# Graph network on one core: TensorE's edge program as a loop over six batches, with addresses lowered ahead of the waits

### What does this kernel compute?

```python
# graph convolution ("degree stage"): sum the scaled rows of the sources
h = X * norm_src
agg = jax.ops.segment_sum(h[src], dst, num_segments=N)
...
# two message-passing layers
m = jnp.concatenate([h[row], h[col]], axis=-1)
m = jax.nn.relu(m @ msg_W1[l].T + msg_b1[l])
m = m @ msg_W2[l].T + msg_b2[l]
agg = jax.ops.segment_sum(m, col, num_segments=h.shape[0])
```

### What was edited?

The plan packs each word with the awaited count in its low seven bits and the places above it. TensorE's program runs its first six batches written out, then a loop with six batches in its body over the rest, then the remainder written out; batch numbers inside the loop are registers, so the columns of the spread and five of the counts to wait for are worked out in registers. Each batch lowers its addresses ahead of its waits, on TensorE and, in `chain`, on VectorE, where the load of the places also moves ahead. In a layer, the sum of batch i - 2 now comes before the combine of batch i. A layer's one-hot ring has three buffers instead of four.

```diff
--- before
+++ after
@@ -685,13 +685,13 @@
                 of = lambda k, j: ik(k).rearrange("o (b j) -> o b j", j=4)[:, :, j]
                 table = m.steps[:].rearrange("o (b k) -> o b k", k=2)
 
-                def pack(to, bits, fields):
+                def pack(to, bits, fields, first):
                     link(nc.vector.tensor_copy(to, fields[0]))
                     for k, field in enumerate(fields[1:]):
-                        link(nc.vector.scalar_tensor_tensor(out=to, in0=field, scalar=bits * (k + 1), in1=to, op0=ALU.logical_shift_left, op1=ALU.bitwise_or))
-
-                pack(table[:, :, 0], 6, [of(2, j) for j in range(4)] + [of(7, 3)])
-                pack(table[:, :, 1], 5, [of(3, j) for j in range(4)] + [of(8, 3)])
+                        link(nc.vector.scalar_tensor_tensor(out=to, in0=field, scalar=first + bits * k, in1=to, op0=ALU.logical_shift_left, op1=ALU.bitwise_or))
+
+                pack(table[:, :, 0], 6, [of(7, 3)] + [of(2, j) for j in range(4)], 7)
+                pack(table[:, :, 1], 5, [of(8, 3)] + [of(3, j) for j in range(4)], 7)
                 nc.vector.tensor_copy(m.slots[:, 0:NB], table[:, :, 1])
                 link(nc.vector.tensor_scalar(tf[:, 2, :], sen_row[0:1, 1:1 + TP].rearrange("o (c j) -> o c j", j=4)[:, :, 3], 1.0, None, ALU.add))
                 link(nc.vector.tensor_copy(ends[:, 0, 0:NCHUNK], tf[:, 2, :]))
...
@@ -740,7 +740,6 @@
     F = P + 1 if degrees else P
     AW = W if degrees else P
     AR = 2 if degrees else 3
-    HR = 3 if degrees else 4
     where = (lambda j: (j // 2) * 512 + (j % 2) * W) if degrees else (lambda j: j * P)
     with ExitStack() as ctx:
         sem = lambda n: m.semaphore(nc, n)
@@ -832,12 +831,15 @@
                                             m.drel[:, 4 * i:4 * i + 4].unsqueeze(2).to_broadcast([P, 4, P]), ALU.is_equal).then_inc(s_hot, 1)
 
                 def chain(i):
+                    if i % 8 == 0:
+                        slots[0] = load(mybir.EngineType.DVE, m.slots[0:1, i:i + 8])
+                    place = [acc[:, bass.ds(slots[0][i % 8] // (1 << (7 + 5 * j)) % 32 * AW, F)] for j in range(4)]
+                    for at in place:
+                        nc.vector.lower_ap(at)
                     dve.wait_ge(s_seg, i + 1)
                     for j in range(4):
                         s = 4 * i + j
-                        if s % 32 == 0:
-                            slots[0] = load(mybir.EngineType.DVE, m.slots[0:1, i:i + 8])
-                        to = acc[:, bass.ds(slots[0][i % 8] // (1 << (5 * j)) % 32 * AW, F)]
+                        to = place[j]
                         if s >= 1:
                             dve.wait_ge(s_chain, s)
                         nc.vector.scalar_tensor_tensor(out=to, in0=to, scalar=m.keep[:, s:s + 1], in1=ps_a[:, i % AR, where(j):where(j) + F],
@@ -882,74 +884,95 @@
 
             @block.tensor
             def _(pe):
-                def spread(i):
-                    if i >= 2:
+                word = {}
+
+                def fetch(i, b):
+                    if b % 2 == 0:
+                        word[0] = load(mybir.EngineType.PE, m.steps[0:1, bass.ds(2 * i, 4)])
+
+                def due(b):
+                    return [nc.tensor.compute_val(word[0][b % 2 * 2 + k] & 127) for k in range(2)]
+
+                def row(b, j):
+                    return ring[:, bass.ds(word[0][b % 2 * 2] // (1 << (7 + 6 * j)) % 64 * W, F)]
+
+                def slot(b, j):
+                    return ring[:, bass.ds(word[0][b % 2 * 2 + 1] // (1 << (7 + 5 * j)) % 32 * P + RE * W, P)]
+
+                def addressed(aps):
+                    for at in aps:
+                        nc.tensor.lower_ap(at)
+                    return aps
+
+                def started(i, at):
+                    return not isinstance(i, int) or i >= at
+
+                def spread(i, b):
+                    if started(i, 2):
                         pe.wait_ge(s_turned, 2 * i - 2)
                     for j in range(4):
-                        s = 4 * i + j
-                        last = nc.tensor.matmul(ps_d[:, i % 2, j * P:(j + 1) * P], m.drel[:, s:s + 1].to_broadcast([P, P]), m.ident_h[:],
+                        last = nc.tensor.matmul(ps_d[:, b % 2, j * P:(j + 1) * P], m.drel[:, bass.ds(4 * i + j, 1)].to_broadcast([P, P]), m.ident_h[:],
                                                 start=True, stop=True)
                     last.then_inc(s_drow, 1)
 
-                regs = {}
-
-                def fetch(i):
-                    regs[0] = load(mybir.EngineType.PE, m.steps[0:1, 2 * i:2 * i + 4])
-
-                def arrived(i):
-                    pe.wait_ge(s_prow, (regs[0][i % 2 * 2] >> 24) & 127)
-                    pe.wait_ge(s_n, (regs[0][i % 2 * 2 + 1] >> 20) & 127)
-
-                def row(i, j):
-                    return ring[:, bass.ds(regs[0][i % 2 * 2] // (1 << (6 * j)) % 64 * W, F)]
-
-                def combine(i):
+                def combine(i, b):
+                    landed = due(b)
+                    rows, slots = addressed([row(b, j) for j in range(4)]), addressed([slot(b, j) for j in range(4)])
                     pe.wait_ge(s_turned, 2 * i + 2)
-                    if i >= 3:
-                        pe.wait_ge(s_msg, i - 2)
-                    arrived(i)
+                    pe.wait_ge(s_prow, landed[0])
+                    pe.wait_ge(s_n, landed[1])
                     for j in range(4):
-                        to = ps_m[:, i % 3, j * P:(j + 1) * P]
-                        nc.tensor.matmul(to, m.ident[:], row(i, j), start=True, stop=False)
-                        last = nc.tensor.matmul(to, turned[:, i % 3, j * P:(j + 1) * P], ring[:, bass.ds(regs[0][i % 2 * 2 + 1] // (1 << (5 * j)) % 32 * P + RE * W, P)],
-                                                start=False, stop=True)
+                        to = ps_m[:, b % 3, j * P:(j + 1) * P]
+                        nc.tensor.matmul(to, m.ident[:], rows[j], start=True, stop=False)
+                        last = nc.tensor.matmul(to, turned[:, b % 3, j * P:(j + 1) * P], slots[j], start=False, stop=True)
                     last.then_inc(s_pq, 1)
-                    if i % 2 == 1 and i + 1 < NB:
-                        fetch(i + 1)
-
-                def segment(i):
+
+                def segment(i, b):
                     pe.wait_ge(s_hot, i + 1)
-                    if not degrees:
-                        pe.wait_ge(s_msg, i + 1)
-                    if i >= AR:
-                        pe.wait_ge(s_chain, 4 * (i - AR) + 4)
+                    pe.wait_ge(s_msg, i + 1)
+                    if started(i, 3):
+                        pe.wait_ge(s_chain, 4 * i - 8)
+                    for j in range(4):
+                        last = nc.tensor.matmul(ps_a[:, b % 3, j * P:(j + 1) * P], msg[:, b % 3, j * P:(j + 1) * P], onehot[:, b % 3, j, :], start=True, stop=True)
+                    last.then_inc(s_seg, 1)
+
+                def sum_rows(i, b):
+                    fetch(i, b)
+                    landed, rows = due(b), addressed([row(b, j) for j in range(4)])
+                    pe.wait_ge(s_hot, i + 1)
+                    if started(i, 2):
+                        pe.wait_ge(s_chain, 4 * i - 4)
+                    pe.wait_ge(s_prow, landed[0])
+                    pe.wait_ge(s_n, landed[1])
+                    for j in range(4):
+                        last = nc.tensor.matmul(ps_a[:, b % 2, where(j):where(j) + F], onehot[:, b % 3, j, :], rows[j], start=True, stop=True)
+                    last.then_inc(s_seg, 1)
+
+                def batch(i, b):
                     if degrees:
-                        arrived(i)
-                    for j in range(4):
-                        to = ps_a[:, i % AR, where(j):where(j) + F]
-                        if degrees:
-                            last = nc.tensor.matmul(to, onehot[:, i % HR, j, :], row(i, j), start=True, stop=True)
-                        else:
-                            last = nc.tensor.matmul(to, msg[:, i % 3, j * P:(j + 1) * P], onehot[:, i % HR, j, :], start=True, stop=True)
-                    last.then_inc(s_seg, 1)
-                    if degrees and i % 2 == 1 and i + 1 < NB:
-                        fetch(i + 1)
-
-                fetch(0)
-                if degrees:
-                    for i in range(NB):
-                        segment(i)
-                else:
-                    spread(0)
-                    spread(1)
-                    for i in range(NB + 2):
-                        if i + 2 < NB:
-                            spread(i + 2)
-                        if i < NB:
-                            combine(i)
-                        if i >= 2:
-                            segment(i - 2)
-
+                        sum_rows(i, b)
+                        return
+                    static = isinstance(i, int)
+                    if not static or i + 2 < NB:
+                        spread(i + 2, b + 2)
```

(20 more changed lines are left out.)

### Where does the old version spend its time?

One profiled execution on the slowest core, in us unless ns is written; L12 is line 12 of the kernel. 1 busy time (PEld: TensorE's weight loads), 2 busy tenths in 40 slices (PEclk: granted clock), 3 DMA queues, 4 the chain that ended last, 5 costly groups with the idle time before them and its releaser, 6 DMA issues. The chain is left out here.

```text
span 4328.1 us, 95501 instructions
## 1 busy us (share of the span) xinstructions
PE 3216.0 (74%) x24127; PEld 2788.6 (64%) x24127; DVE 3108.3 (72%) x9942; ACT 2637.7 (61%) x5982; POOL 1770.0 (41%) x1683
## 2 busy tenths in 40 slices
PE   2566630357776997777779999898887899996665
PEld 2433310246665555666669999887776899995555
DVE  6599944345556998999836666699994566667998
ACT  1478700357775445777646666566664566666999
POOL 0000000577750002444477776044446777712332
PEclk9999965565556998999999999999998999998999
DMA  0000029223333776999823444388873344436776
GB/s 5 2 1 1 1 89 355 88 79 103 114 106 135 258 258 238 343 332 331 312 67 109 138 151 152 118 283 278 277 269 113 94 130 148 155 119 214 266 267 215
DMA packets 394271, 726.32 MB, mean 168 GB/s; under 512 B 59549, under 2 KB 61725, under 8 KB 393965
## 3 DMA queue, kind: packets, MB, share of 16 engines
q1 hardware_dynamic: 313996, 568.22, 38.4%
q0 software_dynamic: 37632, 77.15, 6.5%
q10 hardware_dynamic: 42336, 77.09, 4.6%
HBM read 387.53 MB, written 334.68 MB: 167 GB/s over the span
## 5 line engine op out<-in xcount | busy, mean ns | idle before, releaser
L843 DVE SCALAR_TENSOR_TENSOR edges_acc<-edges_acc,keep,edges_ps_a 128x128 f32 (+1 forms) x2352 | 818.6, 348 | 803.0 <-DVE edges_acc L843 459.4
L812 POOL DMA_INDIRECT edges_ring<-table_p,esrc x784 | 818.8, 1044 | 268.2 <-issue 210.0
L913 PE MATMUL edges_ps_m<-edges_ring,ident 128*128 x3136 | 637.1, 285 | 78.2 <-POOLq L801 77.7
L1242 ACT ACTIVATE nodes_z<-nodes_y,nodes_shift,nodes_rstd 128x128 f32<-128x128 f32 x1176 | 487.6, 494 | 261.6 <-DVE nodes_shift L1373 261.0
L931 PE MATMUL edges_ps_a<-edges_ring,edges_onehot 128*128 x1568 | 379.1, 419 | 360.2 <-POOLq L801 241.6
L914 PE MATMUL edges_ps_m<-edges_ring,edges_turned 128*128 x3136 | 613.7, 278 | 0.0
L1201 POOL TENSOR_TENSOR nodes_extra<-ub,deg 128x512 f32<-128x512 f32 x196 | 203.7, 1039 | 977.7 <-POOLq L1443 528.4
L931 PEld LDWEIGHTS edges_ps_a<-edges_ring,edges_onehot 128*128 128x128 f32 x1568 | 328.9, 311 | 410.3 <-issue 410.2
L913 PEld LDWEIGHTS edges_ps_m<-edges_ring,ident 128*128 128x128 f32 x3136 | 482.2, 194 | 86.2 <-issue 86.0
L812 POOL DMA_INDIRECT edges_ring<-table_h,esrc x392 | 370.1, 944 | 357.7 <-DVE edges_ring L823 238.6
L860 ACT ACTIVATE edges_onehot<-iota,minus_drel 128x128 f32<-128x128 f16 x784 | 249.9, 389 | 422.3 <-PEq L1443 237.8
(11 more groups left out here) (287 smaller groups left out, 6749.9 us busy)
## 6 DMA issues: line engine op xcount, KB each, us to landing
table_q<-nodes_q_out ACTq DMA_DIRECT2D x196, 256.0 KB, 3.1
table_p<-nodes_p_out SPq DMA_DIRECT2D x196, 256.0 KB
table_b<-nodes_b_out SPq DMA_DIRECT2D x196, 256.0 KB, 2.4
edges_ring<-table_q SPq DMA_DIRECT2D x196, 256.0 KB
table_t<-edges_acc SPq DMA_DIRECT2D x196, 256.0 KB
nodes_in_a<-table_t SPq DMA_DIRECT2D x196, 256.0 KB
nodes_in_c<-table_b SPq DMA_DIRECT2D x196, 256.0 KB, 3.3
table_s<-edges_acc SPq DMA_DIRECT2D x98, 264.0 KB
```

Source lines behind the costliest of these rows:

```text
L812: nc.gpsimd.indirect_dma_start(out=ring[:, e % RE * W:e % RE * W + P], out_offset=None, in_=table[:, :], in_offset=bass.IndirectOffsetOnAx ...
L843: nc.vector.scalar_tensor_tensor(out=to, in0=to, scalar=m.keep[:, s:s + 1], in1=ps_a[:, i % AR, where(j):where(j) + F], op0=ALU.mult, op1= ...
L913: nc.tensor.matmul(to, m.ident[:], row(i, j), start=True, stop=False)
L1242: nc.scalar.activation(dst[:, b, j * D:(j + 1) * D], src[:, b, j * D:(j + 1) * D], ACT.Identity, scale=rstd[:, b % 2, j, :], bias=shift[:, ...
```

### What were the times without the change?

| | before |
|---|---|
| time, median of 3 (range) | 4336.75 us (4335.32 to 4337.56) |
| profiled execution: own time, span | 4329.77 us, 4328.1 us |
| granted TensorE clock, mean of the span | 0.899 |
| TensorE matmul busy | 3216.0 us (74%) |
| VectorE busy | 3108.3 us (72%) |
| ScalarE busy | 2637.7 us (61%) |
| GpSimd busy | 1770.0 us (41%) |

### What happened to the run time?

New time over old: 1.0097, so slower.

| | before | after |
|---|---|---|
| time, median | 4332.64 us (8 runs) | 4373.61 us (7 runs) |
| ratio, 95% interval | | 1.0097 (1.0085 to 1.0110) |
| profiled execution: own time, span | 4329.77, 4328.1 us | 4389.97, 4388.0 us |
| degree stage, TensorE's first to last matmul | 570.2 us | 518.4 us |
| edge stage of the first layer | 634.2 us | 689.5 us |

The kernel became slower by 0.97%, about 41 us. The stages are read from the timeline of TensorE. The degree stage gave 51.8 us back and the two layers cost 55.3 and 52.5 us.

What follows compares the result with a forecast made beforehand. A two-batch loop of TensorE and VectorE was taken to bound the degree stage, busy TensorE the layers at 2.96 us a batch; minus 45 plus 20 us gave about 4311 us, range 4265 to 4430 us.

Steps and rivals of the forecast that it cites:

- 45 us of gain: Degree stage: register work moved ahead of the wait saves about 0.35 us for some 120 to 140 batches, minus 45 us.
- 20 us of loss: Two layers: added work for TensorE's sequencer, mostly hidden, charged 0.1 us for about 230 batches, plus 20 us.
- I expect most of it to hide, 0.1 us for about 230 batches.: Two layers: register work for four spread columns and five counts, and bunched addresses, mostly hides behind matmuls; plus 20 us.
- bunching: Layers: the eight addresses stand together ahead of the combine instead of between its matmuls; no size of its own.
- The strongest way to the other side: Layers: TensorE's sequencer becomes the limit at 3.4 us a batch, costs 100 us, about 4395 us; slower overall had 0.41.
- 2.96 us of busy TensorE: Layers: TensorE busy all the time for most of the stage, 2.96 us a batch, its register work hidden behind matmuls.
- the 0.24 us gaps between VectorE's updates: Degree stage: some 0.2 us of each 0.24 us gap between VectorE's four updates read as register work behind the wait.
- TensorE's 0.84 us of delay behind the wait: Degree stage: TensorE starts 0.84 us after VectorE's last update; about 0.4 us of it read as register work.
- 0.35 us was counted: Degree stage: gain of about 0.35 us a batch for some 120 to 140 batches, from 2.62 to 2.15 to 2.3 us.
- The rival: Layers, from the follow-up experiments: new sum and combine order or one-hot ring of three makes engines wait; up to 3.34 us a batch.

### Why was the prediction wrong?

**The outcome.** The kernel went from 4332.6 to 4373.6 us because two effects work against each other. In the profiled executions the stage that sums rows for the convolution went from 570 to 518 us, and the edge stages of the two layers from 634 and 637 us to 690 us each. The prediction had both with the right sign, but 45 us of gain against 20 us of loss; measured were 52 us against 108 us. These two executions lie 60 us apart, the medians 41 us; 15 us stand in a last stage that the change does not touch.

**The step that failed: "I expect most of it to hide, 0.1 us for about 230 batches."** The register work that the loop gives TensorE's sequencer did not hide. A batch late in a layer took 3.34 us instead of 2.96 us, and 108 us / 0.38 us makes some 280 batches. The main cause is the register work of the loop in the layers: with their batches written out again and all else as changed, the kernel took 4304.9 us, 69 us less than with the loop (4373.6 us), and with the combine's addresses also back at their matmuls 4274.2 us. The other way of undoing, addresses back at their matmuls but the loop kept, gave 4372.9 us: nothing.

**What in the loop it is.** Load, branch, counts and column addresses add up on one sequencer, and the four column addresses of the spread carry the sum over the limit. With the loop kept, the combine's addresses at their matmuls and only the spread's columns made constant (so that the selection matrices were of the wrong batch), the kernel took 4275.3 us instead of 4372.9 us, a batch 2.96 us, and TensorE was busy all the time. The idle times that had shown at the load and at the loop's end were gone, though both were still executed. So the places where idle time shows are those where the sequencer's lead (the matmuls handed over and not yet run) is used up, not those that cost most.

The records alone do not make this sum: the four address instructions have records of 46 ns, 0.18 us a batch, and taking them away returned 0.37 us. But the starts of the records in the traces show that a record is not the whole price. In the loop these four follow each other at 124 ns, and behind every record of the sequencer lies a pause, most often about 58 ns between two register instructions and 78 ns where a matmul is handed over between them. Means of 36 batches of the second layer, from 3600 us of the span on:

| | batch | sequencer's records | their time | pauses up to 130 ns | longer pauses |
|---|---|---|---|---|---|
| before | 2.96 us | 14.5 | 1.48 us | 0.93 us | 0.55 us |
| after | 3.34 us | 19.5 | 1.86 us | 1.31 us | 0.18 us |
| after, combine's addresses at their matmuls | 3.35 us | 20.5 | 1.86 us | 1.49 us | none |
| the same, columns constant | 2.96 us | 16.5 | 1.68 us | 1.16 us | 0.12 us |

In the third row records and pauses fill the whole batch, and no pause is longer than 109 ns: the sequencer never stands still, and its 3.35 us are the length of the batch. With constant columns they come to 2.84 us, just under TensorE's own 2.96 us, and longer pauses appear again. Before the change they were 2.41 us, so the layers had at most 0.55 us a batch to spare, and the third row's loop adds 0.94 us.

The Trainium skill, "Advanced Engine Details and Errata", Sequencer Loop, says that the sequencer puts an engine's instructions into a queue, and that further ones can be read and queued while a control instruction executes. That fits the trace before, where 2.41 us of register records and pauses in each batch left TensorE without a gap. The same page, Control Flow Timing, gives about 108 ns for a compare-and-branch; this trace has a median of 208 ns.

**The second cost, bunching.** The prediction named it beside the added work, without a price. With the batches written out, the bunch of ten register instructions ahead of the combine lengthened every batch by 0.16 us (3.12 us) and cost 31 us; the same instructions between the combine's matmuls cost nothing. The trace of that run shows why: from the bunch's first record to the combine's first matmul pass 1.91 us, while the work still queued in front of it, the rest of the last combine, the spread and the sum, covers 1.82 us. In the loop this cost does not add to the other in the measured time, and that is in part chance. With the addresses at their matmuls the sequencer is the limit (the third row). With the bunch it needs less, some 3.2 us, but stands still for 0.33 to 0.36 us ahead of the bunch in the batches without a load, and the bunch then lets TensorE run dry.

**What was right.** The strongest way to the other side was told as TensorE's sequencer becoming the limit of the layers at 3.4 us a batch, with a loss of 100 us; that came, at 3.34 us and 108 us. The range held the time. The error was to take 2.96 us of busy TensorE as room for more register work: the sequencer's own records, which the trace before has, were not added up.

**The degree stage.** The prediction read the 0.24 us gaps between VectorE's updates as address work behind the wait, and that held: four updates went from about 2.15 to 1.51 us. It also counted on TensorE's 0.84 us of delay behind the wait. That delay fell to 0.05 us, yet it brought nothing more: with VectorE's addresses alone moved ahead, and TensorE's program as before, the stage took 515.8 us against 518.4 us with everything moved, and the kernel 4278.4 us, 53 us faster than before. So the 52 us of gain come from VectorE's addresses, a little more than the 45 us that were counted on (2.62 to 2.18 us a batch, 0.44 us where 0.35 us was counted). With VectorE's part alone TensorE's granted clock rose between 1100 and 1200 us of the span from 0.57 to 0.81 (0.76 with the whole change), a mean of stretches at 1.2 and at 2.4 GHz, with more batches in the same time; how much of the gain comes by way of the clock is not separated. ScalarE's busy share there rose from 76% to 89%. That ScalarE's one-hot is now the limit there fits these numbers, but no run tested it.

**The rival.** That the new order, with the sum ahead of the combine, or the one-hot ring of three made the engines wait for each other is refuted for the 0.38 us: with both kept, and loop and bunch undone, a batch took 2.96 us. Beside the kernel before, each layer stays 1 to 7 us longer in the runs that reach 2.96 us, also in the one with the old order and ring; this remainder was not followed up.

### What carries over to other kernels?

An engine that is busy all the time may stand close to its sequencer's limit: before putting its loop counter into addresses, add up the register instructions of one round, each with the pause behind its record (2.41 of 2.96 us here before the change), and keep the addresses in the body constant where that is possible. Lowering an address ahead of a wait pays where the engine waits on a dependent chain, as VectorE did here (four updates 2.15 to 1.51 us); on an engine that never waits, a bunch of register work only drains its queue, and it is better spread between the long instructions. When idle time moves with an edit but the round keeps its length, as 3.33 us did here, the place where the idle time shows need not be the cost: look whether the sequencer ever stands still.

### What was not expected of the hardware?

- A load of four words on TensorE takes 0.33 us and a branch 0.21 us in the records, yet both cost nothing in the run with constant columns; with the loop's column addresses beside them they showed as about 0.5 us of idle each (2.99, 3.47 and 3.97 us).
- On TensorE's sequencer a register instruction takes its record and a pause: spread addresses with records of 46 ns start 124 ns apart. In the loop with the combine's addresses at their matmuls every pause lies between 54 and 109 ns, 1.49 us of a 3.35 us batch.
- With the batches written out and the bunch kept, the sequencer stood still, mostly for 0.45 or 0.84 us, ahead of nearly every bunch (in the loop with the combine's addresses at their matmuls the same handing over of the sum's matmuls fits into a pause of 80 ns), and the bunch began when 33 records (16 weight loads, 17 matmuls) were still to start ahead of the combine, 1.82 us of work. The Trainium skill, "Advanced Engine Details and Errata", Engine Queue Depths, gives 64 for TensorE; no run here shows how the page's figure counts, and this lead is smaller in records. That the sequencer stood still speaks for a fixed lead and against the rate at which matmuls enter the queue; what fixes it is left open.
- Linked VectorE updates with prepared addresses follow each other at 0.38 us (1.51 us for four), with 0.35 us for one, so nearly all of the 0.24 us of idle time between them was address work.
